# Full-width weights for the dt and decay-sum matmuls, and an earlier gate, in the first phase of a Mamba-style layer

**Profile.** The page is one execution under the profiler, slowest core; times in us unless marked ns, Lnnn a source line. Parts: engine busy times, 40 slices in busy tenths (PEclk is TensorE's granted clock), DMA queues, the critical chain, the costliest instruction groups (busy, mean ns, idle before and its releaser), DMA issues.

```text
span 2337.4 us, 50773 instructions
## 1 busy us (share of the span) xinstructions
PE 2284.9 (98%) x16508; PEld 1958.6 (84%) x16508; DVE 1839.4 (79%) x3391; ACT 1425.4 (61%) x3223; POOL 1142.7 (49%) x927
## 2 busy tenths in 40 slices
PE   6999999999988999999999999999999999999998
PEld 5777777777777888988888888888888888888897
DVE  6887878787878778777777777787777777777876
ACT  4555555555576666666656666666666666666663
POOL 2434343333314555555555555554555555555555
PEclk9999999999999999999999999999999999999999
DMA  6332323232343444333344343334434333444431
GB/s 209 110 116 94 132 94 132 94 132 94 116 138 119 160 141 147 126 118 118 128 154 154 134 139 118 118 118 153 154 131 153 118 118 118 136 157 143 146 128 55
DMA packets 158652, 301.48 MB, mean 129 GB/s; under 512 B 26528, under 2 KB 65440, under 8 KB 158112
## 3 DMA queue, kind: packets, MB, share of 16 engines
q1 hardware_dynamic: 158624, 301.13, 38.3%
HBM read 230.80 MB, written 70.29 MB: 129 GB/s over the span
## 4 chain that ended last, share of the span: by engine, by line
PE 66%; DMA 2%; ACT 1%; DVE 1%; issue 1%; POOL 0%; POOLq 0%; SPq 0%; ACTq 0%; DVEq 0%
PE s_proj L1669 26%; PE s_out L1669 15%; PE s_state_ps L1737 4%; PE s_state_ps L1669 4%; PE s_g_ps L1669 4%; PE s_pair L1725 3%; PE s_pair L1752 3%; PE s_out L1752 2%; PE s_pair L1767 2%; DMA ahead_w_in_raw<-cum_rows 2%; PE s_out L1767 2%; ACT ahead_w_in_raw L1319 1%; PE s_g_ps L1711 1%; PE s_pair L1777 0%; DVE s_wo_lo L1460 0%
## 5 line engine op out<-in xcount | busy, mean ns | idle before, releaser
L1669 PE MATMUL s_proj<-ahead_x_split,ahead_front 128*128 128x260 f32 (+1 forms) x5376 | 717.6, 288 | 4.7 <-PEq L44 3.2
L1669 PEld LDWEIGHTS s_proj<-ahead_x_split,ahead_front 128*128 128x128 f32 x5376 | 672.4, 190 | 26.4 <-issue 18.4
L1472 DVE SCALAR_TENSOR_TENSOR ahead_w_in_raw<-s_proj,ahead_taps,ahead_w_in_raw 128x256 f32<-128x256 f32 x960 | 456.5, 481 | 174.0 <-ACT ahead_w_in_raw L1297 154.6
L1192 POOL TENSOR_TENSOR s_ct_grown<-s_ct_grown,s_ct 128x1024 f32<-128x1024 f32 x128 | 305.9, 2401 | 119.6 <-DMA s_ct_grown<-grow_rows 118.9
L1319 ACT ACTIVATE ahead_w_in_raw<-ahead_w_in_raw,s_cum 128x128 f32<-128x128 f32 x1024 | 325.2, 389 | 52.4 <-DMA ahead_w_in_raw<-cum_rows 51.7
L1297 ACT ACTIVATE ahead_w_in_raw<-s_proj,ahead_tap_bias,ahead_taps 128x256 f32<-128x256 f32 x320 | 180.1, 563 | 279.1 <-DVE s_xs L1483 141.2
L1669 PE MATMUL s_out<-s_wo_hi,s_y_hi 128*128 128x512 f32 x512 | 203.7, 398 | 1.9 <-DVE s_y_lo L1538 1.9
L1669 PE MATMUL s_out<-s_wo_hi,s_y_lo 128*128 128x512 f32 x512 | 203.2, 397 | 0.0
L1669 PE MATMUL s_out<-s_wo_lo,s_y_hi 128*128 128x512 f32 x512 | 202.2, 395 | 0.0
L1218 POOL TENSOR_TENSOR s_gz<-s_xs,s_gz 128x512 f32<-128x512 f32 x128 | 165.1, 1302 | 67.2 <-DVE s_xs L1532 66.9
L791 PE MATMUL f_ps_k<-ahead_front 128*128 128x512 f32 x768 | 182.9, 393 | 6.7 <-DVE ahead_front L599 3.1
(11 more groups left out here) (188 smaller groups left out, 4553.9 us busy)
## 6 DMA issues: line engine op xcount, KB each, us to landing
ahead_w_in_raw<-cum_rows SPq DMA_DIRECT2D x128, 512.0 KB, 5.3
s_ct_grown<-grow_rows SPq DMA_DIRECT2D x128, 512.0 KB, 6.0
ahead_x_raw<-xh_cols SPq DMA_DIRECT2D x32, 520.0 KB, 4.2
ahead_x_raw<-xl_cols SPq DMA_DIRECT2D x32, 520.0 KB, 5.2
xh_cols<-ahead_front SPq DMA_DIRECT2D x16, 1024.0 KB, 4.4
xl_cols<-ahead_x_split SPq DMA_DIRECT2D x16, 1024.0 KB, 6.8
s_gate<-gate_rows SPq DMA_DIRECT2D x32, 512.0 KB, 7.3
s_residual<-in_L_attn_u SPq DMA_DIRECT2D x32, 512.0 KB, 8.4
```

Source lines behind the costliest of these rows:

```text
L1192: nc.gpsimd.tensor_tensor(v, v, ct[:, c * P:(c + 1) * P].unsqueeze(1).to_broadcast([P, HALF, P]), ALU.mult)\
L1472: nc.vector.scalar_tensor_tensor(acc[:, q % 2, :], proj_ps[q % 2][:, t + 1:t + 1 + T], taps[:, j, t:t + 1], acc[:, q % 2, :], ALU.mult, AL ...
L1669: last = nc.tensor.matmul(out, a(k), b(k), start=(k == 0 and j == 0), stop=(k == blocks - 1 and j == 2))
```

**Old kernel.**

| | before |
|---|---|
| measured time, median of 3 | 2336.54 us (2335.72 to 2337.71) |
| profiled execution: time, span | 2339.11 us, 2337.4 us |
| TensorE (PE) busy | 2284.9 us, 98% |
| PE weight loads (PEld) busy | 1958.6 us, 84% |
| VectorE (DVE) busy | 1839.4 us, 79% |
| ScalarE (ACT) busy | 1425.4 us, 61% |
| GpSimd (POOL) busy | 1142.7 us, 49% |
| granted TensorE clock, mean | 0.995 of full speed |

**Reference program.**

```python
xn = layernorm(x)
# first phase: feed-forward
xr = mu_r * xn + (1 - mu_r) * x_prev      # x_prev: xn one token before
xk = mu_k * xn + (1 - mu_k) * x_prev
r = sigmoid(xr @ W_r.T)
k = square(relu(xk @ W_k.T))
g = silu(r * (k @ W_v.T))
# first phase: dt and decays of the Mamba layer
dt = softplus(xn @ W_in[:, -16:] + dt_bias)
A_cum = cumsum(-exp(A_log) * dt)          # within a chunk
# second phase: projections, convolution, scan, gated norm, output
out = x + mamba(xn, dt, A_cum) * g
```

**Patch.** The dt weights, 32 columns (16 high, 16 low), get 96 columns of zeros behind them, and both dt matmuls use all 128; the low half of the tokens now meets the low weights too, in rows that were left out before. The decays to be summed, 64 columns, get 64 of zeros, so the sum fills 128 rows of PSUM; ScalarE copies 128 rows out, and the transpose is 128 by 128. The zeros of the dt weights are set once by VectorE, those of the decays once by GpSimd. In the loop, VectorE gates the first v product after the second mixed block instead of the third.

```diff
--- before.py
+++ after.py
@@ -91,15 +91,16 @@
         xs_hi = front(4)
         xs_lo = ahead.x_split[:, 0:KD * T].rearrange("p (k t) -> p k t", k=KD)
         w_next = [ahead.weights(0), ahead.weights(1)]
-        w_dt = sb("w_dt", [P, KD, 2 * N_HEAD], F32R)
+        w_dt = sb("w_dt", [P, KD, P], F32R)
         zeros = sb("zeros", [P, KD, HALO])
         dt_raw = dt_[0:2 * N_HEAD, 0, :]
-        cum_row = kr[0:C * N_HEAD, KD - 1, 0:P]
+        cum_wide = kr[:, KD - 1, 0:P]
+        cum_row = cum_wide[0:C * N_HEAD, :]
         grow_row = kr[0:C * N_HEAD, KD - 1, P:2 * P]
         AT_CUM = 2 * C * N_HEAD
-        AT_LAST = AT_CUM + C * N_HEAD
+        AT_LAST = AT_CUM + P
         sp = sb("sp", [P, 6, C * N_HEAD])
-        decay_in = sb("decay_in", [P, 2, C // 2, N_HEAD])
+        decay_in = sb("decay_in", [P, 4, C // 2, N_HEAD])
         tail = sb("tail", [P, 2, C // 2, N_HEAD])
         dtb, head_par = ahead.dtb, ahead.head_par
 
@@ -252,7 +253,7 @@
             load_small(sp_)
             sp_.wait_ge(turned, KD)
             sp_.dma_start(u[:, :, :], u_tile(1)).then_inc(u_loaded, 16)
-            sp_.wait_ge(consts_set, 4 + n_batch)
+            sp_.wait_ge(consts_set, 5 + n_batch)
             for b in range(n_batch):
                 for cols in (xh_cols, xl_cols):
                     sp_.dma_start(x_guard(cols, b), zeros[:, :, :], allow_slow_non_contiguous=True)\
@@ -295,11 +296,12 @@
             pool.memset(eps[:, :], LN_EPS).then_inc(consts_set, 1)
             pool.memset(xt[:, :, T:T + 1], 0.0).then_inc(consts_set, 1)
             pool.memset(zeros[:, :, :], 0.0).then_inc(consts_set, 1)
+            pool.memset(decay_in[:, 2:4, :, :], 0.0).then_inc(consts_set, 1)
             pool.wait_ge(pool_step, 1)
 
             for b in range(1, n_batch):
                 pool.memset(keep[:, b * N_PER_BATCH:b * N_PER_BATCH + 1], 0.0).then_inc(consts_set, 1)
-            pool.wait_ge(consts_set, 4 + n_batch)
+            pool.wait_ge(consts_set, 5 + n_batch)
             STEPS = 3
 
             def norm(n, first_tile=False):
@@ -438,7 +440,7 @@
             def cum_rows_out(n):
                 act.wait_ge(cumr_done, n + 1)
                 act.wait_ge(kalo_done, (n + 1) * KD)
-                nc.scalar.activation(cum_row, ps_t[0][0:C * N_HEAD, 0:P], ACT.Copy).then_inc(cumrows_done, 1)
+                nc.scalar.activation(cum_wide, ps_t[0][:, 0:P], ACT.Copy).then_inc(cumrows_done, 1)
 
             def grow_rows_out(n):
                 act.wait_ge(cumrows_done, n + 1)
@@ -449,7 +451,7 @@
                 if not first_tile:
                     act.wait_ge(dec_stored, 16 * n)
                     act.wait_ge(tail_set, 2 * n)
-                v = ps_t[1][:, AT_CUM:AT_LAST].rearrange("p (r c h) -> p r c h", r=2, h=N_HEAD)
+                v = ps_t[1][:, AT_CUM:AT_CUM + C * N_HEAD].rearrange("p (r c h) -> p r c h", r=2, h=N_HEAD)
                 nc.scalar.activation(four(D_CUM), v, ACT.Copy).then_inc(cum_set, 1)
 
             def chunk_decays(n):
@@ -680,7 +682,7 @@
                 if not first_tile:
                     dve.wait_ge(cumr_done, n)
                 neg = head_par[:, 0:N_HEAD].unsqueeze(1).unsqueeze(1)
-                nc.vector.tensor_tensor(decay_in[:, :, :, :], dt_now, neg.to_broadcast([P, 2, C // 2, N_HEAD]),
+                nc.vector.tensor_tensor(decay_in[:, 0:2, :, :], dt_now, neg.to_broadcast([P, 2, C // 2, N_HEAD]),
                                         ALU.mult).then_inc(a_set, 1)
 
             def tails(n, first_tile):
@@ -707,7 +709,7 @@
                 add_parts(n, first_tile)
                 softplus(n, first_tile)
                 if not last_tile:
-                    mix(n + 1, "k", between={2: lambda: gated(n, 0)})
+                    mix(n + 1, "k", between={1: lambda: gated(n, 0)})
                 else:
                     next_low(0)
                     next_low(1)
@@ -738,8 +740,11 @@
             dve.wait_ge(ahead.params_loaded, 16 * ahead.N_SMALL)
             nc.vector.tensor_scalar(dtb[:, :], dtb[:, :], 0.5, None, ALU.mult).then_inc(dtb_set, 1)
             dve.wait_ge(wdt_hi_set, 1)
-            nc.vector.tensor_tensor(w_dt[:, :, N_HEAD:], w_dt_raw, w_dt[:, :, 0:N_HEAD].bitcast(F32),
+            nc.vector.tensor_tensor(w_dt[:, :, N_HEAD:2 * N_HEAD], w_dt_raw, w_dt[:, :, 0:N_HEAD].bitcast(F32),
                                     ALU.subtract).then_inc(wdt_set, 1)
+            dve.wait_ge(consts_set, 5 + n_batch)
+            nc.vector.tensor_copy(w_dt[:, :, 2 * N_HEAD:], zeros[:, :, 0:1].to_broadcast([P, KD, P - 2 * N_HEAD]))\
+                .then_inc(wdt_set, 1)
             dve.wait_ge(neg_exp, 1)
             nc.vector.tensor_scalar(head_par[:, 0:N_HEAD], head_par[:, 0:N_HEAD], -1.0, None, ALU.mult)\
                 .then_inc(neg_set, 1)
@@ -794,13 +799,13 @@
 
             def project_dt(n, first_tile):
                 if first_tile:
-                    pe.wait_ge(wdt_set, 1)
+                    pe.wait_ge(wdt_set, 2)
                 else:
                     pe.wait_ge(cumrows_done, n)
                 pe.wait_ge(xslo_done, (n + 1) * KD)
                 for k in range(KD):
-                    nc.tensor.matmul(ps_t[0][0:2 * N_HEAD, :], w_dt[:, k, :], xs_hi[:, k, :], start=(k == 0), stop=False)
-                    last = nc.tensor.matmul(ps_t[0][0:N_HEAD, :], w_dt[:, k, 0:N_HEAD], xs_lo[:, k, :], start=False,
+                    nc.tensor.matmul(ps_t[0][:, :], w_dt[:, k, :], xs_hi[:, k, :], start=(k == 0), stop=False)
+                    last = nc.tensor.matmul(ps_t[0][:, :], w_dt[:, k, :], xs_lo[:, k, :], start=False,
                                             stop=(k == KD - 1))
                 last.then_inc(dt_done, 1)
 
@@ -819,7 +824,7 @@
                 pe.wait_ge(a_set, n + 1)
                 if not last_tile:
                     pe.wait_ge(xt_done, (n + 1) * KD + 1)
-                nc.tensor.matmul(ps_t[0][0:C * N_HEAD, 0:P], decay_in[:, :, :, :].rearrange("p r c h -> p (r c h)"),
+                nc.tensor.matmul(ps_t[0][:, 0:P], decay_in[:, :, :, :].rearrange("p r c h -> p (r c h)"),
                                  tri[:, :], start=True, stop=True).then_inc(cumr_done, 1)
 
             def turn_sums(n, last_tile):
@@ -827,7 +832,7 @@
                     pe.wait_ge(xt_done, (n + 1) * KD + 2)
                 pe.wait_ge(cumrows_done, n + 1)
                 apart(pe, pe_passed)
-                nc.tensor.transpose(ps_t[1][:, AT_CUM:AT_LAST], cum_row, ident[0:C * N_HEAD, 0:C * N_HEAD])\
+                nc.tensor.transpose(ps_t[1][:, AT_CUM:AT_LAST], cum_wide, ident[:, :])\
                     .then_inc(cumt_done, 1)
 
             def last_sums(n):
```

**Outcome.** Change in run time: +0.18%.

| | before | after |
|---|---|---|
| median of 20 runs | 2337.68 us (2333.68 to 2343.25) | 2343.00 us (2335.03 to 2346.53) |
| runs of 2341 us or more | 3 of 20 | 14 of 20 |
| profiled execution: time, span | 2339.11 us, 2337.4 us | 2342.32 us, 2340.6 us |
| granted TensorE clock, mean | 0.995 | 0.994 |

The ratio is 1.0018, 95% interval 1.001 to 1.0025: slower by about 0.2%, where no difference was forecast. The ratio lies just within the 0.2% that the forecast thought likely and its interval reaches beyond; the median lies 4 us above the range of 2331 to 2339 us.

What follows compares the result with a forecast made beforehand. The prediction held that VectorE's unbroken row of operations and the late ScalarE set the first phase's tile, so TensorE's 0.9 us a tile turns into waiting. Adding 0.4 us once at the start, it forecast 2336.6 us, range 2331.0 to 2339.0 us.

Steps and rivals of the forecast that it cites:

- the loop's gain: First-phase loop: TensorE would gain about 0.9 us a tile from the sooner gate and the full weights.
- The wait at the first gate: First-phase v products: the third waits for VectorE's gating of the first, 0.5 us a tile; gating one block sooner removes it.
- The narrow sums: First phase, cumulative sum and 64 by 64 turn: next weight load not prefetched; full weights give back perhaps 0.4 us a tile.
- the eight dt matmuls: First phase: full width gains nothing here, as one goes every 0.23 us at 32, 16 or 128 columns.
- The gain is lost again at the third k product: First phase: TensorE's 0.9 us a tile becomes a longer wait there for ScalarE's first Relu, held up by VectorE's mix.
- the fill at the start: Kernel start: VectorE's zero fill of 128x384 elements stands ahead of the first dt product, estimated at plus 0.4 us, once.
- What is left is the start.: Whole kernel: with the loop's gain lost in waiting, only the start changes the time, by plus 0.4 us.

**Why the prediction was wrong.**

The prediction was that the loop's gain is lost again, that 0.4 us at the start are added, and that nothing else moves: 2336.6 us. (From the 2336.54 us at hand the sum gives 2336.9 us.) Measured were 2343.00 us, 1.0018 times before (1.001 to 1.0025).

**The main cause of the outcome.** The loss arises in the second phase, which the change doesn't touch, behind a load that lands late. In the profiled executions the changed kernel is 1.27 us behind at TensorE's first sum of squares of the second phase and 5.55 us one step later; that step took 51.31 us before and 55.59 us after. In it ScalarE waited 2.97 us for the load of cumulative decays instead of 1.32 us. So VectorE's next product began after GpSimd's multiply instead of ahead of it and took 1.76 us instead of 0.43 us. TensorE then stood idle 2.84 us, and the granted clock was 0.58 of full speed for the next 4 us. (The distance at the last sum of squares, 4.07 us, isn't this step's 4.28 us alone: the steps between add 1.67 us, and the last one, late in the kernel before, takes 3.15 us off.)

Two pairs of runs show that the difference arises in the second phase and goes with the order of its loads. With the second phase left out the kernels took 672.03 and 672.17 us. Whole, but with the decay load issued ahead of the two 520 KB token loads in both, they took 2332.08 and 2332.33 us, where as they were they took 2337.68 and 2343.00 us. That the one step makes up the difference of the medians is read from the traces, one of each kernel, and no run isolates it.

The Trainium skill, "DMA: Bandwidth & Descriptors", section "Issuing engines are not separate DMA queues", says that all transfers run on the same 16 DMA engines and interleave. The traces agree: the decay load was used 6.6 us after its issue behind the token loads, and 4.4 us after it ahead of them. For the clock, the Trainium skill's "TensorE: Matmul & The Clock Gate", section "HAM oscillation — how this bites in real kernels", tells of a kernel in which waits for transfers between matmuls bring the slow clock back each time. The trace agrees in kind: the 0.58 goes with the idle time of 2.84 us, which here comes from VectorE, itself held up by the transfer.

**The wait at the first gate, 0.5 us a tile, was to vanish.** Right with the gate alone: moved by itself, it left TensorE no wait for a gate, and the waits turned up at the third k product, where they grew from 0.2 us to 7.4 us. With the full weights too it didn't hold. TensorE then reaches the fourth v product early enough to wait for the second gate, whose place in VectorE's row is the same, and its waits for gates went from 7.5 us to 9.5 us. The prediction looked at the wait that was removed and not at the next one of the same kind. The miss cost nothing in the total, because what TensorE gains there is lost again either way.

**The narrow sums cost TensorE time that full weights give back, perhaps 0.4 us a tile.** Right. The cumulative sum holds it 0.14 us instead of 0.36 us, and its weights load under the matmul before. With the widths alone TensorE's waits grew by 6.4 us in 15 tiles, 0.43 us a tile, at an unchanged period; that is the time given back. That TensorE gains nothing from the eight dt matmuls is right too: one still goes every 0.23 us.

**The gain is lost again at the third k product.** Right, and the best supported step, if not all of it there. TensorE's waits there for ScalarE's Relu grew from 0.2 us to 6.8 us, the tile period stayed at 39.7 us, and the first phase alone changed by 0.14 us. A chain through VectorE, ScalarE and GpSimd paces the tile (VectorE also waits 50 us in 15 tiles for GpSimd's operand of the mix); in neither trace does one of the three wait for a v product.

**Plus 0.4 us for the fill at the start.** The size was nearly right: the first dt product starts 0.53 us after VectorE's split of the weights instead of 0.26 us, so 0.27 us. It is not the cause of the loss. With the fill moved into VectorE's idle time the kernel still took 1.0014 times before (1.0003 to 1.0026). Of the 1.3 us at the end of the first phase in the profile most is not from the fill either: 0.49 us are there ahead of it. Such distances differ from execution to execution. The kernel before reached this point at 663.18 us whole and at 665.46 us with the second phase left out, and the changed kernel so cut was there at 662.33 us, ahead of both.

**"What is left is the start."** This is the step that failed: it put the second phase at nothing, as a block that only starts later or earlier. But its time is not fixed. It has a step that took 51.31 us in one trace and 55.59 us in the other, by the landing of one load. The kernel before may have it too: 3 of its first 20 runs took 2341 us or more, against 14 of 20 of the changed kernel, and on a second chip 18 of 35. But its one trace, of 2339.11 us, is without it, so that this is what makes its longer runs is not shown. Luck of the sample had a small part: the median of 20 runs before is 1.1 us above that of the three at hand, 2335.72 to 2337.71 us, which didn't show the spread.

**What stays open.** Why the changed kernel meets the late load more often. The traces show one steady difference in that step: in every traced whole kernel with the added VectorE instruction, VectorE pauses 0.24 us without a wait ahead of the output's gating, and the token loads are issued 0.33 us later against TensorE, so 1.6 us ahead of the decay load instead of 1.9 us. With the gate alone, which adds no instruction, the distance is 1.9 us, and yet its trace has the late step. So the distance alone doesn't decide it, and that it shifts the odds is not shown. What the pause is, no run shows. Nor could the parts of the loss be divided: gate alone and fill alone each measured 1.0008, with intervals from 0.9998 up to 1.0018 and 1.0019, and the widths alone 1.0017 (1.0006 to 1.0027). On the second chip, 9, 10 and 12 of 12 runs of these three took 2341 us or more, where the kernel before had half. The exchange of the loads was measured on a third set of runs, in which the kernel before had a median of 2336.99 us and the changed kernel without the exchange was not run. It also shortened the other steps, from 51.43 us in the mean to 51.22 us in most, so it doesn't weigh the one step alone.

**What to carry to other kernels.**

Removing a wait in a loop is worth nothing when a chain through other engines sets the period; find the wait behind it that can grow, and the next wait of the same kind. When a change costs a fraction of a per cent, date it with the same instruction in both traces, step by step to the end, before blaming what was edited: here 4.3 us came in one step of an untouched phase, and 3.2 us went in another. Cut both kernels at the phase boundary and compare. Where an engine in the critical order waits for a load, issue that load ahead of large ones that aren't due yet: exchanging two here made the kernel before 0.22% faster (0.9978, 0.9968 to 0.9989). And look at what a late engine then runs into: a delay of 1.65 us became an idle time of 2.84 us because a GpSimd operation had begun in the meantime.

**What was not expected of the hardware.**

- VectorE's product of 128x256 elements took 0.43 us ahead of a GpSimd multiply of 128x1024 and 1.5 to 2.2 us when it began 0.4 to 1.1 us behind one; in all seven long steps it ended 0.28 us after the multiply did.
- Full weights of 128 columns were loaded under the matmul before in places where narrower ones weren't. The 128 by 64 and the 64 by 128 loads of the first phase began only as their own matmuls did, 0.32 us after the start of the matmul before; with full size the matmul followed at 0.23 us. But the dt weights of 32 and 16 columns did load under the matmul before, and so did 128 by 64 loads that follow each other in the second phase, so width alone isn't the rule.
- The transpose of 128 by 128 held TensorE 0.03 us, from 304.22 to 304.25 us, where that of 64 by 64 held it at least 0.27 us.
- One added instruction, run once at the start, went together with a pause of 0.24 us on the same engine in the second phase, 700 us later.
